# A hybrid transformer kernel's prologue: stacks of 75 rows, later constants filled after the first keys, x in pieces, first keys on ScalarE's queue

## The diff under test

- The extra rows move from 96 to 98 down to 72 to 74, and nothing between is cleared; score matmuls contract 72 and 75 rows in place of 96 and 99. The ones in the four k stacks come by DMA from a small tile that VectorE sets.
- The causal mask, the FFN's selection matrix and other later constants are filled by GpSimd after the first parts are cut, and the projection is padded by VectorE inside the attention block.
- The row biases are broadcast by DMA in place of matmuls and copies; the q and k biases are loaded in the setup block, on ScalarE's queue.
- x of sequence 1 is loaded in the setup block, of sequence 2 behind q of unit 0, of sequence 3 behind unit 1, and of 4 to 7, 8 to 11 and 12 to 15 behind units 1, 3 and 5. The FFN weights follow unit 7. Each piece has a semaphore of its own.
- The nine key DMAs of unit 0 are issued by ScalarE; all others stay with SyncE.

```diff
@@ -26,8 +26,8 @@
 HL = 8
 PARTS = 3
 ROWS = PARTS * PARTS * D
-KROWS = 96
-MROWS = KROWS + PARTS
+MROWS = ROWS + PARTS
+CROWS = 96
 E, ED = 8, 64
 M = 64
...
@@ -102,45 +109,28 @@
     return a
 
 
-def clear_stacks(eng, a, n, cleared):
-
-
-    eng.memset(a.q_stack[n][64:KROWS, :, :].bitcast(F32), 0.0).then_inc(cleared, 1)
-    eng.memset(a.k_stack[n][64:KROWS, :, :].bitcast(F32), 0.0).then_inc(cleared, 1)
-    eng.wait_ge(cleared, 2)
-    eng.memset(a.k_stack[n][KROWS:MROWS, :, :].bitcast(F32), TWO_ONES).then_inc(cleared, 1)
-    eng.wait_ge(cleared, 3)
-
-
-def load_next(sp, g, src):
-
-    for part in range(2):
-        for f in range(2):
-            at = 128 * part + 64 * f
-            sp.dma_start(g.qk_bias[64 * f:64 * f + 64, part:part + 1],
-                         src.a_b[at:at + 64].rearrange("(l d c) -> d l c", d=D, c=1),
-                         allow_slow_non_contiguous=True).then_inc(g.qk_bias_in, 16)
+def load_x(sp, g, src, n):
+
+    sp.dma_start(g.x_all[:, 4 * n:4 * n + 4], src.x_v[:, 4 * n:4 * n + 4]).then_inc(g.x_rest[n - 1], 16)
+
+
+def load_ffn(sp, g, src):
+
+    for dst, w in ((g.w_gate, src.gate), (g.w_up, src.up)):
+        sp.dma_start(dst[:, 0:4, :].rearrange("c n (e d) -> c (n e) d", e=2),
+                     w.rearrange("e c d -> c e d")).then_inc(g.ffn_in, 16)
+    sp.dma_start(g.w_gate[:, 4, :], src.s_gate).then_inc(g.ffn_in, 16)
+    sp.dma_start(g.w_up[:, 4, :], src.s_up).then_inc(g.ffn_in, 16)
+    sp.dma_start(g.w_down[:, 0:4, :], src.down.rearrange("(n e) d h -> (e d) n h", e=2)).then_inc(g.ffn_in, 16)
+    sp.dma_start(g.w_down[:, 4, :], src.s_down).then_inc(g.ffn_in, 16)
+    sp.dma_start(g.w_router[:, :], src.router).then_inc(g.ffn_in, 16)
     for part in range(2):
         sp.dma_start(g.qk_bias[:, 2 + part:3 + part], src.b_b[128 * part:128 * part + 128].rearrange("(n c) -> n c", c=1),
-                     allow_slow_non_contiguous=True).then_inc(g.qk_bias_in, 16)
-    sp.dma_start(g.x_all[:, 1:4], src.x_v[:, 1:4]).then_inc(g.x_next, 16)
-
-
-def load_rest(eng, g, src):
-
-    for q in range(1, 4):
-        eng.dma_start(g.x_all[:, 4 * q:4 * q + 4], src.x_v[:, 4 * q:4 * q + 4]).then_inc(g.x_rest, 16)
-    for dst, w in ((g.w_gate, src.gate), (g.w_up, src.up)):
-        eng.dma_start(dst[:, 0:4, :].rearrange("c n (e d) -> c (n e) d", e=2),
-                     w.rearrange("e c d -> c e d")).then_inc(g.ffn_in, 16)
-    eng.dma_start(g.w_gate[:, 4, :], src.s_gate).then_inc(g.ffn_in, 16)
-    eng.dma_start(g.w_up[:, 4, :], src.s_up).then_inc(g.ffn_in, 16)
-    eng.dma_start(g.w_down[:, 0:4, :], src.down.rearrange("(n e) d h -> (e d) n h", e=2)).then_inc(g.ffn_in, 16)
-    eng.dma_start(g.w_down[:, 4, :], src.s_down).then_inc(g.ffn_in, 16)
-    eng.dma_start(g.w_router[:, :], src.router).then_inc(g.ffn_in, 16)
-
+                     allow_slow_non_contiguous=True).then_inc(g.ffn_in, 16)
+
+    sp.wait_ge(g.select_first, 1)
     for n in range(1, PARTS):
-        eng.dma_start(g.select[E * n:E * n + E, :, :], g.select[0:E, :, :]).then_inc(g.select_stacked, 16)
+        sp.dma_start(g.select[E * n:E * n + E, :, :], g.select[0:E, :, :]).then_inc(g.select_stacked, 16)
 
 
...
@@ -186,33 +162,37 @@
                 for m, w in ((4, a_w[256:384, :]), (2, b_w[0:128, :]), (3, b_w[128:256, :]), (5, b_w[256:384, :]),
                              (6, out_w)):
                     sp.dma_start(w_rows[:, m, :], w).then_inc(weights_in, 16)
-                sp.wait_ge(select_first, 1)
-                sp.wait_ge(x_first, 16)
+                sp.dma_start(g.x_all[:, 1:2], x_v[:, 1:2]).then_inc(g.x_next, 16)
+                for m, b in enumerate((a_b[256:384], b_b[256:384], out_b)):
+                    sp.dma_start(g.row_bias[:, m, :], b.rearrange("(a n) -> a n", a=1).to_broadcast([128, C]))\
+                        .then_inc(g.row_bias_in, 16)
 
             @block.scalar
             def _(act):
-                act.dma_start(g.x_all[:, 0:1], x_v[:, 0:1]).then_inc(x_first, 16)
-                act.dma_start(pj[:, :], src.proj.rearrange("h d m -> (h d) m")).then_inc(proj_in, 16)
-                for m, b in enumerate((a_b[256:384], b_b[256:384], out_b)):
-                    act.dma_start(bias_rows[:, m, :], b.rearrange("(a n) -> a n", a=1)).then_inc(weights_in, 16)
-
+                act.dma_start(g.x_all[:, 0:1], x_v[:, 0:1]).then_inc(g.x_first, 16)
+                for part in range(2):
+                    for f in range(2):
+                        at = 128 * part + 64 * f
+                        act.dma_start(g.qk_bias[64 * f:64 * f + 64, part:part + 1],
+                                      a_b[at:at + 64].rearrange("(l d c) -> d l c", d=D, c=1),
+                                      allow_slow_non_contiguous=True).then_inc(g.qk_bias_in, 16)
+                act.dma_start(g.proj_rows[:, :], src.proj.rearrange("h d m -> (h d) m")).then_inc(g.proj_in, 16)
+
+                act.wait_ge(transposed, 4)
+                act.activation(g.weights_t[:, 0:4, :], ps_w[0][:, :, :], ACT.Copy).then_inc(copied, 1)
                 act.wait_ge(transposed, 7)
-                act.activation(g.weights_t[:, 0:4, :], ps_w[0][:, :, :], ACT.Copy).then_inc(copied, 1)
                 act.activation(g.weights_t[:, 4:7, :], ps_w[1][:, 0:3, :], ACT.Copy).then_inc(copied, 1)
 
             @block.gpsimd
             def _(pool):
                 pool.memset(g.ident[:, :], 0.0).then_inc(filled, 1)
                 pool.memset(g.mask_neg[:, :], 0.0).then_inc(filled, 1)
-                pool.memset(g.causal01[:, :], 1.0).then_inc(filled, 1)
-                pool.wait_ge(filled, 3)
+                pool.wait_ge(filled, 2)
                 pool.affine_select(out=g.ident[:, :], in_=g.ident[:, :], compare_op=ALU.not_equal, fill=1.0,
-                                   base=0, pattern=[[-1, 128]], channel_multiplier=1).then_inc(idents, 1)
+                                   base=0, pattern=[[-1, 128]], channel_multiplier=1).then_inc(g.idents, 1)
                 diag = g.mask_neg[:, T - 128:T]
                 pool.affine_select(out=diag, in_=diag, compare_op=ALU.is_ge, fill=NEG,
                                    base=0, pattern=[[-1, 128]], channel_multiplier=1).then_inc(constants, 1)
-                pool.affine_select(out=g.causal01[:, :], in_=g.causal01[:, :], compare_op=ALU.is_ge, fill=0.0,
-                                   base=0, pattern=[[1, 128]], channel_multiplier=-1).then_inc(constants, 1)
                 pool.memset(g.half_power[:, :], -0.5).then_inc(constants, 1)
                 for n in range(2):
                     pool.memset(a.v_aug[n][:, :, :, :], 0.0).then_inc(values_cleared, 1)
@@ -222,48 +202,51 @@
                     for r in range(2):
                         pairs = a.v_aug[n][:, :, :, :].rearrange("p j (q r) w -> p (j q) r w", r=2)
                         pool.memset(pairs[:, :, r, 16 * r + D:16 * r + D + 1], 1.0).then_inc(value_ones, 1)
-                pool.wait_ge(value_ones, 4)
-                clear_stacks(pool, a, 2, cleared2)
 
             @block.vector
             def _(dve):
-                dve.memset(ones_row[:, :], 1.0).then_inc(ones_set, 1)
-                dve.memset(g.earlier[:, :, :], 0.0).then_inc(cleared, 1)
-                dve.memset(g.pair_mask[:, :], 0.0).then_inc(cleared, 1)
-                dve.memset(g.select[:, :, :].bitcast(F32), 0.0).then_inc(cleared, 1)
-                dve.wait_ge(cleared, 3)
-                for e in range(1, E):
-                    dve.memset(g.earlier[:, e, 0:e], 1.0).then_inc(constants, 1)
-                for r in range(2):
-                    dve.memset(g.pair_mask[M * r:M * r + M, 16 * r:16 * r + 16], 1.0).then_inc(constants, 1)
-                dve.wait_ge(idents, 1)
+                dve.wait_ge(g.idents, 1)
                 dve.tensor_copy(g.ident_bf[:, :], g.ident[:, :]).then_inc(constants, 1)
-                dve.tensor_copy(g.select[0:E, :, :], g.ident[0:E, 0:E].unsqueeze(2).to_broadcast([E, E, ED]))\
-                    .then_inc(select_first, 1)
-                clear_stacks(dve, a, 0, cleared0)
-
-                dve.tensor_reduce(g.slot_mask[:, :], g.ident[:, :].rearrange("p (g s d) -> p s g d", g=4, s=GROUP),
-                                  axis=AX.XY, op=ALU.add).then_inc(slots_marked, 1)
-                dve.wait_ge(proj_in, 16)
-                dve.wait_ge(slots_marked, 1)
-                for s in range(GROUP):
-                    dve.tensor_scalar(g.proj_pad[:, s, :], pj[:, :], g.slot_mask[:, s:s + 1], None, ALU.mult)\
-                        .then_inc(proj_padded, 1)
-                dve.wait_ge(biases_up, 1)
-                for m in range(3):
-                    dve.tensor_copy(g.row_bias[:, m, :], ps_w[2][:, m, :]).then_inc(copied, 1)
 
             @block.tensor
             def _(pe):
-                pe.wait_ge(weights_in, 16 * 12)
-                pe.wait_ge(idents, 1)
+                pe.wait_ge(weights_in, 16 * 9)
+                pe.wait_ge(g.idents, 1)
                 for m in range(7):
```

(131 more changed lines are left out.)

## What the kernel has to compute

```python
x = x + softmax_attention(layernorm(x), W_a, b_a)        # causal, 16 heads of 8 channels, no output projection
x = x + ffn(layernorm(x), ...)                           # shared expert + top 2 of 8 experts of width 64
x = x + linear_attention(layernorm(x), Wqkv, bqkv, Wout, bout, proj)   # relu features of 64, chunks of 128, Wout
x = x + ffn(layernorm(x), ...)                           # the same weights again

def softmax_attention(x, W, b):                          # x (16, 512, 128)
    q, k, v = split(x @ W.T + b)
    att = softmax(where(causal, q @ k.T / sqrt(8), -inf))
    return att @ v
```

## Baseline

| what | value |
|---|---|
| median of 3 runs (lowest to highest) | 1715.65 us (1713.22 to 1718.16) |
| the profiled execution: its own time, its span | 1713.73 us, 1711.5 us |
| TensorE (PE) busy | 1585.2 us, 93% |
| VectorE (DVE) busy | 1225.9 us, 72% |
| ScalarE (ACT) busy | 921.4 us, 54% |
| GpSimd (POOL) busy | 370.2 us, 22% |
| mean granted TensorE clock | 0.974 of full speed |
| queue of SyncE and of the stacks (q1): packets, MB | 57696, 47.36 |

### Profiler output for the unedited kernel

One profiled execution on the slowest core, in us unless ns is written; L12 is line 12 of the kernel. 1 busy time (PEld: TensorE's weight loads), 2 busy tenths in 40 slices (PEclk: granted clock), 3 DMA queues, 4 the chain that ended last, 5 costly groups with the idle time before them and its releaser, 6 DMA issues. The chain is left out here.

```text
span 1711.5 us, 40693 instructions
## 1 busy us (share of the span) xinstructions
PE 1585.2 (93%) x14765; PEld 931.4 (54%) x14765; DVE 1225.9 (72%) x4271; ACT 921.4 (54%) x1458; POOL 370.2 (22%) x525
## 2 busy tenths in 40 slices
PE   2489999999999998799999799999999996999999
PEld 1134444444444443466665477777777775666665
DVE  5578888888888883677777366666666655777775
ACT  1167777777777776334444355555555552444433
POOL 5134444444444433100001000001000001000000
PEclk9789999999999999899999899999999998999999
DMA  3745444444444440000000000000000000000000
GB/s 59 141 75 67 66 67 61 68 65 67 66 69 67 58 57 2 1 1 0 0 0 0 1 2 2 2 2 2 3 2 2 3 2 2 1 25 0 25 25 25
DMA packets 59405, 50.67 MB, mean 30 GB/s; under 512 B 8019, under 2 KB 57702, under 8 KB 59238
## 3 DMA queue, kind: packets, MB, share of 16 engines
q1 hardware_dynamic: 57696, 47.36, 17.5%
q10 hardware_dynamic: 1542, 1.08, 0.4%
HBM read 5.68 MB, written 4.19 MB: 6 GB/s over the span
## 5 line engine op out<-in xcount | busy, mean ns | idle before, releaser
L562 DVE CUSTOM_DVE_ANT_0 summed_rows<-ps_max,mask_neg 128x512 bf16<-128x512 f32 (+3 forms) x1024 | 449.9, 485 | 84.5 <-PE ps_max L657 81.7
L490 ACT ACTIVATE probs<-ps_exp 128x512 f32<-128x512 f32 x640 | 362.0, 597 | 148.8 <-PE ps_exp L681 139.3
L657 PE MATMUL ps_max<-k_stack,q_stack 96*128 96x512 bf16 (+3 forms) x1024 | 251.4, 310 | 44.7 <-DMA k_stack<-parts 27.4
L1299 DVE TENSOR_TENSOR l_attn<-l_ps_attn,causal 128x1024 f32<-128x1024 f32 x128 | 156.8, 1225 | 167.2 <-PE l_ps_attn L1397 167.1
L681 PE MATMUL ps_exp<-q_stack,k_stack 99*128 99x512 bf16 (+3 forms) x1024 | 246.5, 302 | 13.1 <-DMA q_stack<-max_rows 4.7
L932 ACT ACTIVATE f_silu<-f_ps_gate 128x512 f32<-128x512 f32 x160 | 95.7, 598 | 230.7 <-PE f_ps_gate L1079 230.3
L657 PEld LDWEIGHTS ps_max<-k_stack,q_stack 96*128 96x128 bf16 x1024 | 81.0, 98 | 232.3 <-DVE row_max L562 162.5
L1065 PEld LDWEIGHTS f_ps_out<-w_down,f_hidden 128*128 128x128 f32 x1280 | 165.2, 192 | 55.5 <-issue 39.0
L717 PE MATMUL ps_pv<-probs,v_aug 128*32 128x512 f32 (+3 forms) x2048 | 190.3, 444 | 1.6 <-POOL probs L444 1.5
L1065 PE MATMUL f_ps_out<-w_down,f_hidden 128*128 128x128 f32 x1280 | 171.7, 278 | 2.5 <-DVE x_all L1006 2.5
L1079 PE MATMUL f_ps_gate<-f_xn_t,w_gate 128*128 128x512 f32 x320 | 170.6, 616 | 0.0
(11 more groups left out here) (159 smaller groups left out, 2214.0 us busy)
## 6 DMA issues: line engine op xcount, KB each, us to landing
q_stack<-parts SPq DMA_DIRECT2D x288, 64.0 KB
k_stack<-parts SPq DMA_DIRECT2D x288, 64.0 KB
out_x<-x_all SPq DMA_DIRECT2D x3, 1024.0 KB, 5.1
x_all<-in_L_attn_a_x SPq DMA_DIRECT2D x1, 768.0 KB, 4.9
q_stack<-max_rows ACTq DMA_DIRECT2D x32, 24.0 KB
out_x<-x_all SPq DMA_DIRECT2D x1, 512.0 KB, 3.2
out_x<-x_all SPq DMA_DIRECT2D x2, 256.0 KB, 2.9
x_all<-in_L_attn_a_x ACTq DMA_DIRECT2D x1, 256.0 KB, 2.9
```

The source lines that it names most:

```text
L490: act.activation(dst, src, ACT.Exp, scale=SCALE).then_inc(exp_done, 1)
L562: return dve.tensor_tensor_reduce(summed_rows[:, n % 3, col:col + w], bank[:, col:col + w], g.mask_neg[:, T - w:T], 1.0, LOWEST, ALU.add, ...
L657: return pe.matmul(bank[:, col:col + 128 * (j + 1)], qs[0:KROWS, hl, 128 * j:128 * j + 128], ks[0:KROWS, hl, 0:128 * (j + 1)], start=True, ...
L1299: dve.tensor_tensor(attn[:, u % 2, k].rearrange("p r j t -> p (r j) t"), ps_attn[:, :, :].rearrange("p r (j t) -> p (r j) t", j=TILES), g. ...
```

## Measured

Run time went down by 0.73%.

| | before | changed |
|---|---|---|
| median (lowest to highest) | 1714.74 us (1712.92 to 1718.16), 5 runs | 1701.23 us (1699.06 to 1704.51), 5 runs |
| the profiled execution's span | 1711.5 us | 1699.2 us |
| TensorE, VectorE busy | 1585.2, 1225.9 us | 1587.7, 1213.8 us |
| mean granted clock | 0.974 | 0.975 |

The changed kernel is faster by 13.5 us of the medians, ratio 0.9927, 95% interval 0.9913 to 0.9941. That is inside the predicted range, and 6 us short of the predicted gain.

A forecast was written before the change was run, and what follows sets the result against it. The prediction took a chain of waits, not an engine, to bound the first 87 us; its gains of 23.6 us less 4 us taken back gave 1715.65 - 20 = 1696 us, range 1687 to 1705.

The forecast's parts named there:

- The third term: First 87 us: VectorE's 8.6 us wait for x goes, with x of the third batch behind q of unit 0.
- The first term: Setup block: without VectorE's clearing, padding and bias copies the LayerNorm starts near 10.3 us, not 15.17: about 5 us.
- the second term: Stacks of unit 0: keys issued on ScalarE's queue share the engines, so the last lands 6 to 8 us sooner: 7 us.
- The clock: After the stall TensorE runs at clock 0.50, still so in 87 to 95 us: 3 us counted for that.
- The insertions: x and FFN weights passing between stacks can delay a following unit: 4 us taken back, mostly after unit 7.
- The contraction: Matmuls contracting 72 rows instead of 96: should change no matmul's time.

## Review

### Why the prediction was nearly right, and which step failed

A unit is half of a sequence's heads, its stacks are 18 small DMAs, and group n is the row maxima of step n of 128; unit u is first needed by group 4u.

**What bounds the kernel there.** The prediction said that a chain of waits, not an engine, bounds the first 87 us. So it was: in the kernel before TensorE was busy for 29.6 of them and VectorE for 48.2.

**Main cause of the measured 13.5 us.** It is SyncE's queue. In the kernel before, 3 MB of x and the FFN weights were issued behind unit 1 and held that queue until 79.1 us, so the stacks of unit 2, whose parts were ready at 60.5 us, landed at 94.3 us. In the changed kernel they landed at 74.5 us. The prediction had no term for this: it named only VectorE's wait for x, and not the stacks that stood behind x in the same queue. With only these loads moved later, in the kernel before, the time was 1708.5 us, ratio 0.9953 (0.9939 to 0.9967), which is 8.1 of the 12.5 us that the ratio of the whole change gives (0.9927; a second series of the changed kernel gave 0.9917, 0.9887 to 0.9947). The remaining 4.4 us, 1 to 8 by the two intervals (an estimate), belong to the other parts together, which no run took one by one; the trace shows 2.7 us of them at the first exponential.

**The third term: VectorE's 8.6 us wait for x goes.** The size was right: between the fifth and the sixth group of maxima the changed kernel takes 5.0 us where the kernel before took 13.7. The reason given was not. The prediction took it for a wait for the x of sequence 2; that x had landed by 24 us, and the wait was for sequences 4 to 15. Nor was the wait by itself the price: with the wait alone moved to sequence 4 the kernel took 1724.6 us, 8.5 us more than the kernel before. TensorE then stood 16.6 us for unit 2's stacks, and they landed at 100.3 us, 6.0 us later than in the kernel before.

**The first term: setup 5 us shorter.** Measured 4.2: the LayerNorm starts at 11.02 us in place of 15.17. Of the missing 0.9 the small tile of ones, set ahead of the LayerNorm, takes 0.4.

**The step that failed: the second term, 7 us from the keys of unit 0 on ScalarE's queue.** The prediction read a DMA share of 0.58 with one queue as room for a second. With both, the first scores came 0.7 us earlier where the first two terms asked for 12; since the setup gave 4.2, the second queue cost some 3.5 us there in place of giving 7. The stacks of unit 0 share one rate, about 0.95 us each, whoever issues them (the prediction's "over a microsecond" counts from the first issue and takes in the 3.3 us to the first landing). With SyncE held until unit 0 had landed, so that two queues carried nothing but its 18 stacks, the landings stayed 0.98 and 0.95 us apart and the scores began at 43.9 us; with all 18 on one queue they began at 43.1 to 43.3 us. On the second queue without the hold the packets of the key stacks ended 1.9 us apart (median), since they took turns with q of unit 0, and then with a piece of x and the stacks of unit 1, which nobody needed yet, and the scores began at 47.0 us. The Trainium skill, page "DMA: Bandwidth & Descriptors", section "Issuing engines are not separate DMA queues", says the same: DMAs of different issuing engines run on the same 16 DMA engines and interleave. This trace agrees, 18 stacks in 19 to 20 us on one queue or two.

The first scores moved to 43 us would not by themselves have been a gain. With the keys put back on SyncE's queue and nothing else, they began 3.7 us earlier, and the kernel took 1706.5 us, ratio 0.9941 (0.9921 to 0.9962), no better than the changed one: unit 1 landed 2.5 us later, and the stretch at half clock lasted 41.0 us in place of 30.7. With the keys left on ScalarE's queue and SyncE held, unit 1 landed 0.7 us earlier than in the changed kernel, the stretch lasted 27.3 us, and the kernel took 1697.1 us, ratio 0.9879 (0.9857 to 0.9902).

**The clock, 3 us.** The lead of the changed kernel was 10.3 us at the first exponential, 13.8 at group 8, where the kernel before waited for unit 2's stacks, 11.9 at group 10 and 12.5 at group 24. What the clock gave in this is not separated from those stacks; together they gave 2.2 net. The stretch at clock 0.50 itself is nearly as long (30.7 against 34.1 us); only less of it is dead time.

**The insertions, 4 us taken back.** Measured nothing from group 10 on: the lead was 11.9, 12.5, 12.5 and 12.6 us at groups 10, 24, 32 and 40, and the last piece of x and the weights behind unit 7 were issued at 127 and 165 us in between. The loss of 1.9 us between groups 8 and 10 is not assigned; with the loads alone moved, in the kernel before, the lead stayed at 11.0 us there.

**The contraction, no change.** So it was: at full clock a score matmul of 512 columns took 382 ns with 96 rows and with 72.

**The sum.** Predicted 19.6. The second term and the setup gave 0.7 in place of 12; the wait and the clock, with the earlier stacks of unit 2 that no term named, gave 11.8 of 11.6; the insertions cost 0 of 4. That makes 12.5, which is the lead at group 24. In the profiled execution a drop to half clock at 267.3 us, absent from a second trace of the same kernel, cost some 4 us, and the stages behind were 3 us shorter, which no part of the change explains. That the measured time fell into the range was in part luck: two errors of opposite sign, 11 us (the first two terms) and 4 us (the insertions), left one of 6 to 7, and the third term could come true in its size only because the same edit also brought the stacks of unit 2 forward.

**Left open.** Why a stack lands every 0.95 us in some stretches and every 0.6 us in others, also with the engines idle in the slow ones; why holding SyncE made unit 1 quicker; and why the clock came back at 96.7 us with only the keys put back on SyncE's queue, and at 83 to 90 us in the changed kernel and its two variants with the hold. No run separated these.

### What to carry to other kernels

A DMA share of 0.58 did not mean here that a second queue brings 0.42 more: see first what the transfers of that shape reach, then order them by when they are needed, and put nothing beside the urgent ones. When a wait disappears from the profile, ask which transfer would have been late next; here the wait for x hid a longer one for the stacks behind x in the same queue. Moving bulk loads behind the stacks that are needed first, in the queue that also feeds the pipeline, gave most of the gain, and gave it without touching a single computation.

### What the runs showed of the hardware

- A copy of 64 KB within on-chip memory, 64 rows of 1 KB onto 8 partitions, landed every 0.94 us in unit 0 of the kernel before and every 0.96 to 1.0 us in unit 1, that is 66 to 70 GB/s, with the mean share of 16 DMA engines at 0.58 in 34 to 41 us. In that stretch there were 468 packets of 1 KB and 56 of 4 bytes, that is about 8 small ones to each such DMA of 64 large ones. The Trainium skill, page "DMA: Bandwidth & Descriptors", section "Why a DMA increments its semaphore by 16 and not by 1", says that each participating engine ends with one write to the semaphore, and that the number of engines is the largest up to 16 that divides the slowest dimension of both sides. With 64 and 8 that is 8, as counted here, and half of the engines fit a share near 0.5 for a saturated stream (an estimate). That this is what sets 0.94 us was not tested.
- The same copies landed every 0.60 to 0.79 us in other stretches (unit 1 after the hold, units 2 and 3 of the kernel before). The two rates go with how the 8 landings of one stack lie: over units 0 to 11 of all eight traces, 96 in all, the 28 with a median gap under 0.8 us had these landings spread over 0.35 us or more, and the 39 with a spread of 0.30 us or less had gaps of 0.89 to 1.0 us. Which of the two brings the other is not shown.
- On two queues the stacks took turns: with SyncE held, the packets of ScalarE's stacks ended about 2 us apart beside SyncE's and about 0.95 us apart alone.
- Two executions of the same kernel differed by 0.3 us at group 40 and by 5.0 us at group 64, with one 10 us stretch at half clock between, in the middle of a stage where TensorE was busy. The runs of the changed kernel spread from 1695.5 to 1705.1 us, and the clock is not all of it: two of the longer ones, 1702.8 and 1705.1 us, had the highest mean granted clock, 0.985.
